# Spreading the softmax reciprocals of each attention head: f16 parts and selecting matmuls, or repeated fp32 rows and transposes

## The diff under test

Before, GpSimd scales the 8 reciprocals of a head, cuts them into two f16 parts, TensorE turns them with one matmul into PSUM, ScalarE copies them to SBUF as f16, and TensorE spreads them with two matmuls against a matrix of zeros and ones. After, GpSimd writes each reciprocal 32 times side by side in fp32 (128x256 elements in one copy), and TensorE makes the spread with two fp32 transposes of 128x128. The item "sums" leaves a hole in the order of the items, so that the banks of the other items and the waits between them stay what they were, but for the first half of tile 5, which now waits for an older item. The scale factor, the matrix of zeros and ones and the f16 exchange matrix go, and with them four of the instructions that GpSimd ran at the start.

```diff
-            pool.memset(select[:], 0.0).then_inc(consts_ready, 1)
             pool.memset(minus_half[:], -0.5).then_inc(consts_ready, 1)
-            pool.wait_ge(consts_ready, 4)
+            pool.wait_ge(consts_ready, 3)
...
-
-            for n, part in enumerate((HI, LO)):
-                pool.wait_ge(consts_ready, 6 + n)
-                pool.affine_select(out=select[:], in_=select[:], compare_op=ALU.not_equal, fill=1.0, base=-part * QT,
-                                   pattern=[[-1, 2], [-2, 4], [0, s.DK]], channel_multiplier=1).then_inc(consts_ready, 1)
-            pool.wait_ge(consts_ready, 8)
+            pool.wait_ge(consts_ready, 5)
             pool.tensor_copy(keep["exchange_b"][:], exchange[:]).then_inc(consts_ready, 1)
-            pool.tensor_copy(keep["exchange_h"][:], exchange[:]).then_inc(consts_ready, 1)
 
...
-            pe.wait_ge(consts_ready, 10)
+            pe.wait_ge(consts_ready, 6)
...
         if t == 3:
-            items.append(("sums", t, 0))
+            items.append(("hole", t, 0))
         if t == 5:
             items.append(("spread", t, 0))
     PER = len(items)
...
     def item_exists_at(n, idx):
-        return not isinstance(n, int) or item_exists(n, idx)
+        return items[idx][0] != "hole" and (not isinstance(n, int) or item_exists(n, idx))
 
     def by_act(idx):
         kind, t, h = items[idx]
@@ -667,7 +658,7 @@
     def item_exists(n, idx):
         kind, t, _ = items[idx]
         behind = 1 if kind != "half" or t < LAG else 0
-        return 0 <= n - behind < NH
+        return kind != "hole" and 0 <= n - behind < NH
...
+            if items[j][0] == "hole":
+                k -= T_BANKS
+                continue
...
-        recip_scaled_up = sb("recip_scaled_up", [P, QT], F32)
-        recip_cut = sb("recip_cut", [P, 2, 2, QT], F16)
-        recip_T = sb("recip_T", [2 * QT, P], F16)
+        recip_rows = sb("recip_rows", [P, 2, CHUNKS, DK], F32)
         spread = sb("spread", [P, 2, QC], F32)
...
-            def cut_reciprocals(n, p):
+            def repeat_reciprocals(n, p):
 
                 pool.wait_ge(recip_done, n)
+                if real(n, 2):
+                    pool.wait_ge(item_ready, count(n, spread_idx - PER))
                 settle(pool, pool_gate)
-                pool.tensor_scalar(recip_scaled_up[:], recip[:, 1 - p], RECIP_SCALE, 0.0, ALU.mult, ALU.add
-                                   ).then_inc(recip_scaled, 1)
-                pool.wait_ge(recip_scaled, n)
-                settle(pool, pool_gate)
-                pool.tensor_copy(recip_cut[:, 1 - p, HI], recip_scaled_up[:]).then_inc(recip_high, 1)
-                pool.wait_ge(recip_high, n)
-                pool.tensor_tensor(recip_cut[:, 1 - p, LO], recip_scaled_up[:], recip_cut[:, 1 - p, HI],
-                                   ALU.subtract).then_inc(recip_low, 1)
+                pool.tensor_copy(recip_rows[:], recip[:, 1 - p].rearrange("p (c u) -> p u c", u=2).unsqueeze(3)
+                                 .to_broadcast([P, 2, CHUNKS, DK])).then_inc(recip_repeated, 1)
...
                     if t == 2 and real(n, 1):
-                        cut_reciprocals(n, p)
+                        repeat_reciprocals(n, p)
...
-                        dve.scalar_tensor_tensor(out=o_head[:, p], in0=values, scalar=OUT_SCALE / RECIP_SCALE, in1=spread[:, p],
+                        dve.scalar_tensor_tensor(out=o_head[:, p], in0=values, scalar=OUT_SCALE, in1=spread[:, p],
                                                  op0=ALU.mult, op1=ALU.mult).then_inc(o_ready, 1)
...
-                        elif kind == "sums":
-                            act.copy(recip_T[:], bank[0:2 * QT, 0:P]).then_inc(read_act, 1)
                         else:
...
-                        elif kind == "sums":
-                            pe.wait_ge(recip_low, n)
-                            ins = pe.matmul(bank[0:2 * QT, 0:P], recip_cut[:, 1 - p].rearrange("p a u -> p (a u)"),
-                                            exchange_h[:], start=True, stop=True)
                         else:
-                            pe.wait_ge(read_act, count(n, sums_idx, "act"))
+                            pe.wait_ge(recip_repeated, n)
                             for u in range(2):
-                                ins = pe.matmul(bank[:, u * P:(u + 1) * P],
-                                                select[:, u].rearrange("r c d -> r (c d)"), recip_T[:],
-                                                start=True, stop=True)
+                                ins = pe.transpose(bank[:, u * P:(u + 1) * P],
+                                                   recip_rows[:, u].rearrange("p c d -> p (c d)"), exchange[:])
                         ins.then_inc(item_ready, 1)
```

More of the change, by code:

```diff
@@ L40 @@
 WEIGHT_SCALE = 64.0
-RECIP_SCALE = 1024.0
 OUT_SCALE = 16.0
@@ L162, in _ @@
         def _(pool):
-            ident, exchange, select = keep["ident"], keep["exchange"], keep["select"]
+            ident, exchange = keep["ident"], keep["exchange"]
             pool.memset(ident[:], 0.0).then_inc(consts_ready, 1)
             pool.memset(exchange[:], 0.0).then_inc(consts_ready, 1)
-            pool.memset(select[:], 0.0).then_inc(consts_ready, 1)
             pool.memset(minus_half[:], -0.5).then_inc(consts_ready, 1)
-            pool.wait_ge(consts_ready, 4)
+            pool.wait_ge(consts_ready, 3)
             pool.affine_select(out=ident[:], in_=ident[:], compare_op=ALU.not_equal, fill=1.0, base=0,
@@ L657, in attend_phase @@
     spread_idx = items.index(("spread", 5, 0))
-    sums_idx = items.index(("sums", 3, 0))
     def item_exists_at(n, idx):
-        return not isinstance(n, int) or item_exists(n, idx)
+        return items[idx][0] != "hole" and (not isinstance(n, int) or item_exists(n, idx))
     def by_act(idx):
@@ L736, in attend_phase @@
         recip_done = sem("recip_done")
-        recip_scaled, recip_high, recip_low = sem("recip_scaled"), sem("recip_high"), sem("recip_low")
+        recip_repeated = sem("recip_repeated")
         values_ready = sem("values_ready")
@@ L940, in _ @@
         def _(pe):
-            exchange, exchange_b, exchange_h = keep["exchange"], keep["exchange_b"], keep["exchange_h"]
-            select = keep["select"]
+            exchange, exchange_b = keep["exchange"], keep["exchange_b"]
             all_kept = pe.value_load(keep["all_kept"][0:1, 0:1])
@@ L1426, in build @@
             "exchange_b": sb("exchange_b", [P, P], BF16),
-            "exchange_h": sb("exchange_h", [P, P], F16),
-            "select": sb("select", [2 * s.QT, 2, 4, s.DK], F16),
             "woT": sb("woT", [P, 2, s.KT, s.D], F16),
```

## The program it belongs to

```python
# x: (4, 1024, 512), ctx: (4, 1024, 512), mask all true here; 16 heads, D_K = 32
def xattn(q, k, v, mask, w_q, w_k, w_v, w_o, rel_emb):
    query, key_, value = heads(q @ w_q.T), heads(k @ w_k.T), heads(v @ w_v.T)
    scores = jnp.einsum('bhqd,bhkd->bhqk', query, key_) / jnp.sqrt(jnp.float32(D_K))
    rel_pos = rng[:, None] - rng[None, :] + (MAX_SEQ_LEN - 1)
    scores = scores + rel_emb[rel_pos].transpose(2, 0, 1)[None]
    scores = jnp.where(mask, scores, -1000000000.0)
    attn = jax.nn.softmax(scores, axis=-1)
    x = jnp.einsum('bhqk,bhkd->bhqd', attn, value)
    return merge(x) @ w_o.T
x = x + xattn(layernorm(x), ctx, ctx, mask, w_q, w_k, w_v, w_o, rel_emb)
x = x + ffn(layernorm(x), w1, b1, w2, b2)     # 8 experts, 512 -> 2048 -> 512, gelu
```

## Baseline

| | us |
|---|---|
| median of 3 runs | 2099.19 (2099.05 to 2100.37) |
| the profiled execution's own time | 2098.42 |
| its span | 2096.9 |
| PE busy | 2059.6 (98%) |
| DVE busy | 1477.5 (70%) |
| ACT busy | 1262.9 (60%) |
| POOL busy | 257.3 (12%) |

### One profiled run, no edit

How to read it: one execution, slowest core, us unless ns; L and a number is a source line. 1 busy time by engine, 2 the same in 40 slices (tenths; PEclk the granted TensorE clock), 3 DMA queues, 4 the chain that set the end, 5 groups by cost and what they waited for, 6 DMA issues and landing times. The chain is left out here.

```text
span 2096.9 us, 44748 instructions
## 1 busy us (share of the span) xinstructions
PE 2059.6 (98%) x14370; PEld 1149.9 (55%) x14370; DVE 1477.5 (70%) x2467; ACT 1262.9 (60%) x2199; POOL 257.3 (12%) x547
## 2 busy tenths in 40 slices
PE   8999999999999999999999999799999999999999
PEld 5555546666666666666666666444444444444444
DVE  5655538888888888888888888565465555645452
ACT  4333339999999999999999999433233232323221
POOL 1100001211121121122112112100000000000000
PEclk9999999999999999999999999899999999999999
DMA  7766574333333433333343343355343534535210
GB/s 215 208 168 170 140 214 144 111 104 111 123 105 104 127 105 103 120 115 104 109 123 106 103 127 92 111 186 174 121 146 109 157 116 140 177 101 165 81 41 20
DMA packets 292301, 267.13 MB, mean 127 GB/s; under 512 B 182736, under 2 KB 233040, under 8 KB 292176
## 3 DMA queue, kind: packets, MB, share of 16 engines
q1 hardware_dynamic: 272208, 220.97, 35.2%
q0 software_dynamic: 20032, 45.30, 6.9%
HBM read 216.20 MB, written 42.47 MB: 123 GB/s over the span
## 5 line engine op out<-in xcount | busy, mean ns | idle before, releaser
L879 DVE CUSTOM_DVE_ANT_0 biased<-ps_attend,skew 128x1024 f32<-128x1024 f32 x512 | 624.2, 1220 | 117.2 <-PE ps_attend L975 97.5
L916 ACT ACTIVATE probs<-biased,neg_max 128x1024 f32<-128x1024 f32 x512 | 588.1, 1149 | 71.2 <-DVE neg_max L879 53.2
L992 PE MATMUL ps_attend<-exchange,probs 128*128 128x128 f32 x4096 | 552.9, 275 | 4.7 <-ACT probs_T L929 1.3
L992 PEld LDWEIGHTS ps_attend<-exchange,probs 128*128 128x128 f32 x4096 | 472.5, 141 | 138.6 <-ACT probs_T L929 29.7
L1207 ACT ACTIVATE hidden<-ps_feed,b1T 128x512 f32<-128x512 f32 x128 | 87.9, 687 | 497.3 <-PE ps_feed L1376 497.2
L1376 PE MATMUL ps_feed<-xT,w_cut 128*128 128x512 f16 x1536 | 350.2, 379 | 5.4 <-issue 3.6
L1386 PE MATMUL ps_feed<-w_cut,h_cut 128*128 128x512 f16 x1536 | 349.8, 379 | 0.0
L929 ACT COPY probs_T<-ps_attend 128x512 f32<-128x512 f32 x576 | 320.5, 567 | 15.1 <-PE ps_attend L992 15.1
L975 PE MATMUL ps_attend<-k_parts,q_parts 128*128 128x512 f16 x1024 | 310.0, 385 | 4.4 <-issue 3.7
L895 DVE COPY probs_T<-ps_attend 128x512 f32<-128x512 f32 x448 | 304.5, 680 | 1.3 <-PE ps_attend L992 1.2
L955 PE MATMUL ps_attend<-probs_T,v_head 128*32 128x256 f32 x4096 | 273.7, 385 | 0.6 <-DVE o_head L868 0.6
(11 more groups left out here) (94 smaller groups left out, 1537.0 us busy)
## 6 DMA issues: line engine op xcount, KB each, us to landing
weights_in<-in_w SPq DMA_DIRECT2D x128, 512.0 KB, 5.1
skew<-rel_scratch SPq DMA_DIRECT2D x64, 960.0 KB, 4.8
q_parts<-q_scratch SPq DMA_DIRECT2D x128, 128.0 KB, 2.7
k_parts<-k_scratch SPq DMA_DIRECT2D x128, 128.0 KB, 2.8
c_in<-in_ctx SPq DMA_DIRECT2D x8, 1024.0 KB, 6.0
x_in<-in_x POOLq DMA_DIRECT2D x8, 1024.0 KB, 7.9
k_scratch<-qk_cut SPq DMA_DIRECT2D x32, 256.0 KB, 3.2
v_scratch<-v_out SPq DMA_DIRECT2D x32, 256.0 KB, 4.4
```

Source lines behind the costliest of these rows:

```text
L879: dve.tensor_tensor_reduce(out=biased[:, t % 4], in0=ps[:, 2 * (t % 2):2 * (t % 2) + 2].rearrange("p b k -> p (b k)"), in1=skew[:, p, at:a ...
L916: act.activation(probs[:, unit % 4], biased[:, unit % 4], ACT.Exp, bias=neg_max[:, col:col + 1], scale=-1.0, accum_out=row_sum[:, par, uni ...
L992: ins = pe.transpose(bank[:, k * P:(k + 1) * P], probs[:, (t - LAG) % 4, kt * P:(kt + 1) * P], exchange[:])
```

## Expected

The prediction took TensorE's two waits in every head, for ScalarE and VectorE, to decide. Removed work becomes waiting, so the sum is near 0; 0.01 us a head, 0.6 us in all, gives 2098.6 us, range 2091.5 to 2102.

## Measured

The edit hardly moved the run time (-0.16%).

| | before | after |
|---|---|---|
| median of 12 runs, us | 2100.27 (2099.05 to 2106.13) | 2097.05 (2095.43 to 2101.77) |
| ratio after / before | | 0.9984, 95% interval 0.9976 to 0.9992 |
| span of the profiled execution, us | 2096.9 | 2094.4 |

What follows compares the result with a forecast made beforehand.

Steps and rivals of the forecast that it cites:

- two waits: TensorE in every head of attention: 0.4 us until ScalarE has emptied a bank, 0.3 us until VectorE has; both decide.
- the ring: Attention, from the first TensorE wait over tile 5's scores and VectorE's passes to the second; the change sums to near 0.
- the price of what was removed: Turning matmul on TensorE, before the first wait: 0.16 us a head, 10.2 us over 64 heads, all becoming waiting.
- the price of the two old matmuls: At the spread: two fp32 transposes at 0.135 us each replace two f16 matmuls at 0.142 us, 0.3 us waiting behind.
- The first wait: TensorE before tile 4's transposes, 0.41 us late because ScalarE's copies of tile 3 end late, a chain without the change.
- smaller shifts: Allowance in attention beside a sum near 0: 0.01 us a head, 0.6 us in all.
- the chains releasing the banks would move ahead with TensorE: Attention: ScalarE and VectorE, fed by TensorE, move earlier; full 0.16 us a head returns, 2089 us; chance of faster 0.25.
- GpSimd's fp32 copy would slow VectorE: Attention: fp32 writes slow VectorE's passes beside them; 0.05 us a head would give 2102 us; chance of slower 0.08.

## Looking back

### Why the prediction was right on the time and where its steps failed

**The main cause: attention gained nothing, because two waits swallowed all that left TensorE.** The prediction said that TensorE stands twice in every head for a bank that ScalarE, and then VectorE, empties late, that neither chain contains the work removed, and that the removed work would turn into waiting. That held. Some 0.35 us a head left TensorE and, by its own starts, its two waits grew from 0.45 to 0.81 us a head; the attention phase took 1024.0 us after and 1023.4 before. The proof is in two pairs of runs. With three copies of ScalarE and one of VectorE, on the chains that end those waits, cut to a quarter of their columns, the same change took 13.2 us off the attention phase (998.8 to 985.6 us) and 16.9 us off the kernel (2074.3 to 2057.4 us). And with four transposes, 0.44 us, put into heads 1 to 63 where the removed matmul had been, attention again took 1024.0 us. TensorE at 97% busy was not the bound of the phase; the ring over the engines was: scores on TensorE, bias pass on VectorE, exponential on ScalarE, turning on TensorE, and the copy that empties the bank for a later turning.

**The step that was mis-sized: the price of what was removed.** The removed f16 matmul that turned the reciprocals was put at 0.16 us a head, from its start to the next start, and the two new transposes that spread them over the rows at the price of the two old matmuls (0.135 against 0.142 us each). Measured: 0.26 us for the turning matmul, because the eight transposes ahead of it handed over to the scores 0.87 us after their start, and to that matmul 0.97 us after it; and 0.09 us at the spread (from the start of the transposes ahead of it to the start of those behind it 1.53 us after and 1.62 us before), while the wait for VectorE behind it, by TensorE's own starts, grew from 0.27 to 0.37 us. Together 0.35 us a head, 22 us in all, more than twice the 10.2 us of the forecast. It cost the forecast nothing only because the waits took this too, which is luck as far as the size goes. Where nothing waits behind the removed work, the 10.2 us would have been half the gain.

**The first wait was read too large.** The forecast put the wait for ScalarE at 0.41 us, as the weight loads show it. There it was 0.41 us before and 0.67 us after. By TensorE's own starts it was 0.18 and 0.44 us: where nothing waits, the transposes begin 0.44 us after the scores; before the change they began 0.52 us after and ran 0.10 us longer, after it 0.78 us after and again 0.10 us longer. With twelve transposes, 1.31 us, put into each head, 0.86 us showed, so 0.45 us was what the wait held; with four of them no time showed, yet the weight load still had a wait of 0.23 us on its line. Those 0.23 us are no room.

**What the forecast missed altogether: the time moved outside the phase that was changed.** It allowed 0.6 us for "smaller shifts" in attention. The 3.2 us that the kernel gained (0.16%, interval 0.08% to 0.24%) come from two things it did not look at; in the profiled executions, 2.5 us apart, attention added 0.6 us, the projections 3.5, and the feed phase took off 6.6. That they partly cancel is luck: with 28 TensorE instructions in a branch that never runs, and all executed instructions the same, the kernel took 2107.7 us, above the top of the forecast's range (2102 us).

- The feed phase took 765.1 us in place of 771.7 us. The change took 28 TensorE instructions out of the code ahead of it, so that the loads of code fell elsewhere. Before, TensorE stood 1.0 us after the fifth matmul of the first output projection, and 1.5 and 2.1 us after the fifteenth matmul behind the two turns of the feed loop; after, it stood at none of these places. With 28 instructions put back in a branch that never runs, the phase took 771.9 us and TensorE stood after the same fifth and the same fifteenth matmuls (1.1, 1.2 and 1.6 us). The two kernels with shortened copies differ in the same way, 771.3 us with stands of 1.3, 1.6 and 2.1 us against 763.7 us with none. The kernel with four transposes a head, 48 instructions more than after, stood 3.7 and 3.9 us at the two turns, after the fifth matmul; the one with twelve, 144 more, had no such stand and its phase took 766.2 us. The three stands are 1.0 + 1.5 + 2.1 = 4.6 us, and some 3 us more are clock; against these, TensorE waited some 0.9 us less before at the start of the phase and at the turns, which leaves the 6.6. The clock: the 48 matmuls of the first projection took 14.5 us with the stand of 1.0 us before, and 10.5 us after. TensorE was granted 1.2 GHz for half of the 10 us from 1330 in the kernel before, and 2.4 GHz throughout in the kernel after, behind waits of 2.25 and 2.58 us. Whether this part belongs to the change is open. With the 28 instructions put back the matmuls took 14.5 us again, but with two constants that GpSimd makes at the start put back instead, they took 12.15 us behind a wait of 2.56 us and with no stand at all, and the first 36 of the next slice 10.06 us in place of 7.94. So the clock there moves without the stand.
- The projections took 305.3 us in place of 301.8 us. GpSimd no longer made two constants at the start (the matrix of zeros and ones and the f16 exchange matrix) and issued the load of x at 2.4 instead of 4.1 us; TensorE then waited until 12.24 us for the context, 1.7 us that it had not waited before. The first 24 projection matmuls behind that began 1.84 us later and took 7.03 in place of 5.34 us, at a mean granted clock of 0.83 from 14 to 24 us against 1.00. With the two constants put back the phase took 302.3 us, and the kernel 2095.9 us.

In the profiles of all kernels measured here, the five without these constants reached the first scores at 304.2 to 307.7 us, the three with them at 301.8 to 302.3 us, so that this is no scatter of one profile; the five waited 1.7 to 2.4 us for the context. The link from the earlier load to the later context is an inference from the issue times and the wait; no run changed the order of the two loads alone.

The loads of code can be seen as DMA packets of an instruction queue (q8 in the profile). That they are TensorE's is inferred from their pace: between the turns one comes every 23 to 29 us, in which TensorE runs some 110 to 135 matmuls, each with its weight load. Around the first turn of the feed loop they started at these times (start of each packet in the trace, us):

```
before: 1630.2  1636.1  1643.2    TensorE stands until 1638.37
after:  1630.8  1636.4  1644.3    no stand
```

All of them are of 16,384 bytes, and the stand ended 2.3 us after the second packet began. In both kernels one load begins before the turn and the next some six microseconds later. By this account, what differs is how many matmuls TensorE has left in the code that it holds. An estimate from these traces: 28 instructions are 14 matmuls with their weight loads, so the kernel after has 29 where the kernel before has 15. At 0.216 us each they last until about 1640.5 us (from 1634.23), and the load that began at 1636.4 is there by 1638.7. The Trainium skill, "Runtime: NRT & Kernel Launch", section "Instruction fetch mechanics", says that code is loaded in blocks of 16 KiB, one ahead, and that "Branching breaks sequential prefetch": a jump to code that isn't held stalls the engine. The block size agrees with the packets here. A stall there is too, but not at the jump itself, where TensorE stood 0.4 us and by the profile for a load of activations: it came after 5 or 15 matmuls, by this account when the first block behind the jump was used up, and it was shorter by 1.8 to 2.6 us for the ten matmuls (2.2 us) that the block held more.

**The rivals.** That the chains releasing the banks would move ahead with TensorE, so that the full 0.16 us a head came back (2089 us), was refuted: none of it did. That GpSimd's fp32 copy would slow VectorE was refuted too: the copy took 396 ns (0.4 us had been expected), ended over six microseconds ahead of the spread, and VectorE's bias pass took 1219 ns beside 1220 before.

### What to carry to other kernels

Before pricing what a change takes off a busy engine, follow the ring: if a later wait of that engine ends by a chain that does not hold the removed work, the removal buys nothing until that chain is shortened. The Trainium skill, "Perfetto Trace Analysis", section "Optimization Strategies", gives the same advice, to work on the engines that block the matmul engine while it waits; the trace agrees, as shorter copies on ScalarE and VectorE were worth 26.5 us here and less work on TensorE nothing in the phase. Read a wait at the starts of the engine's own instructions against the same pair elsewhere, not at the weight load's idle time. And when a change that moves little also moves code or an early load, compare the phases it does not touch: here they made up the whole measured difference, and dead code alone moved the feed phase by 6.8 us, more than the change moved the kernel.

### What the runs showed of the hardware

- Two kernels that execute the same instructions, with 28 TensorE instructions more or less in a branch never taken, took 2107.7 and 2097.1 us, in separate comparisons at 1.0031 (1.0019 to 1.0043) and 0.9984 (0.9976 to 0.9992) of the kernel before. 6.8 us of their spans' difference lie in the feed phase and 2.4 in the projections, where the cause is open. Where in the code a loop began was worth up to 3.9 us at each of its turns.
- A small f16 matmul between fp32 transposes and f16 scores cost 0.26 us though its own start to the next was 0.16 us: the transposes ahead of it handed over 0.10 us later.
- An earlier DMA issue (by 1.7 us) went with a phase that ended 3.5 us later.
